# Padding the product that subtracts the softmax maxima from 16 rows to 128

## What was changed

The maxima of a query tile are held in 128 columns of which 16 are written, the rest being zero, so that the transposes give 128 rows, and the constant matrix has 128 rows, of which those past the sixteenth are zero. The buffer of the maxima is set to zero once in each layer, and VectorE waits for that before the first maxima. The constant grows from 38.5 KB to 308 KB in DRAM.

```diff
-        indt = sb("indt", [16, KC * FK], U16)
+        indt = sb("indt", [P, KC * FK], U16)
...
-        mx = ar.take([GT, H], BF16)
-        mxT = ar.take([2, GN], BF16, 16)
+        mx = ar.take([GT, P], BF16)
+        mxT = ar.take([2, GN], BF16)
...
-                    dst = ps[0:H, WF, :].bitcast(BF16)
+                    dst = ps[:, WF, :].bitcast(BF16)
                     for t in range(GT):
                         last = T.transpose(dst[:, t * P:(t + 1) * P], mx[:, t, :], idb)
...
-                A.copy(mxT[:, par, :], ps[0:H, WF, :].bitcast(BF16)[:, 0:GN]).then_inc(sem("mxT_ready"), 1)
+                A.copy(mxT[:, par, :], ps[:, WF, :].bitcast(BF16)[:, 0:GN]).then_inc(sem("mxT_ready"), 1)
...
                 prep(l)
+                V_.memset(mx, 0.0).then_inc(sem("mx_zero"), 1)
+                dve.wait_ge(sem("mx_zero"), l + 1)
                 for n in range(KC * GT):
                     maxima(NG * l, n, other=True)
...
-    ind = (np.arange(H)[:, None] == np.arange(KC * FK) // NK) * one_b
+    ind = (np.arange(P)[:, None] == np.arange(KC * FK) // NK) * one_b
```

## The program it belongs to

```python
x = x + jnp.tanh(g_xattn[0]) * _L0_xattn_ref(_layernorm(x, axis=-1), ctx_1024, ctx_1024, ...)
x = x + jnp.tanh(g_ffn[0]) * _L0_ffn_ref(_layernorm(x, axis=-1), ...)       # ternary weights
x = x + jnp.tanh(g_xattn[1]) * _L1_xattn_ref(_layernorm(x, axis=-1), ctx_1024, ctx_1024, ...)
x = x + jnp.tanh(g_ffn[1]) * _L1_ffn_ref(_layernorm(x, axis=-1), ...)       # 8 experts, top 2
# attention, 16 heads of 16:
attn = jnp.einsum('bhqd,bhkd->bhqk', q, k) * SCALE
attn = jax.nn.softmax(attn, axis=-1)
x = jnp.einsum('bhqk,bhkd->bhqd', attn, v)
```

## Where the time went without the edit

| | |
|---|---|
| median of 3 runs | 1322.38 us (1314.68 to 1322.69) |
| profiled execution | 1323.99 us, span 1321.7 us |
| busy: TensorE, VectorE, GpSimd, ScalarE | 1057.9, 948.1, 642.2, 580.4 us |
| the 16-row product (L492) | 160 products, 418 ns mean |
| a 128-row product of the slot (L489) | 160 products, 414 ns mean |
| transposes of the maxima (L447) | 64, 231 ns mean |

### One profiled run, no edit

How to read it: one execution, slowest core, us unless ns; L and a number is a source line. 1 busy time by engine, 2 the same in 40 slices (tenths; PEclk the granted TensorE clock), 3 DMA queues, 4 the chain that set the end, 5 groups by cost and what they waited for, 6 DMA issues and landing times.

```text
span 1321.7 us, 29720 instructions
## 1 busy us (share of the span) xinstructions
PE 1057.9 (80%) x9299; PEld 735.9 (56%) x9300; DVE 948.1 (72%) x2059; ACT 580.4 (44%) x995; POOL 642.2 (49%) x500
## 2 busy tenths in 40 slices
PE   5789999865655666899898723469999999999996
PEld 2334554432433342355455423358888888888886
DVE  6777887858888869677886589846666666666664
ACT  3334555526966983455554346223333333233321
POOL 5344655634544534456654555124444444445444
PEclk9668999876767776899998855569999999999998
DMA  7000000003011100000000067222222223332231
GB/s 251 1 0 1 2 0 0 1 23 127 33 48 48 48 1 0 1 1 1 1 0 1 2 221 254 52 66 41 43 40 48 45 43 48 48 48 45 45 47 17
DMA packets 49183, 57.71 MB, mean 44 GB/s; under 512 B 10643, under 2 KB 43797, under 8 KB 48997
## 3 DMA queue, kind: packets, MB, share of 16 engines
q0 software_dynamic: 15168, 19.50, 9.2%
q1 hardware_dynamic: 28580, 29.07, 7.0%
q10 hardware_dynamic: 5376, 8.39, 1.8%
HBM read 40.02 MB, written 18.74 MB: 44 GB/s over the span
## 4 chain that ended last, share of the span: by engine, by line
PE 56%; DVE 26%; issue 7%; ACT 6%; POOL 3%; DMA 1%; DVEq 1%; POOLq 0%; SPq 0%; ACTq 0%
PE ps L721 16%; PE ps L735 15%; DVE WE L1056 4%; DVE area L1103 4%; PE ps L492 3%; PE ps L506 3%; PE ps L438 2%; PE ps L489 2%; PE ps L491 2%; PE ps L490 2%; PE ps L472 2%; PE ps L394 1%; PE ps L709 1%; ACT WE L858 1%; DVE WE L1039 1%
## 5 line engine op out<-in xcount | busy, mean ns | idle before, releaser
L946 ACT ACTIVATE X<-ps,b1t 128x256 f32<-128x256 f32 x312 | 130.7, 470 | 330.8 <-PE ps L721 330.8
L1671 POOL DMA_INDIRECT out<-area x78 | 129.6, 1661 | 205.2 <-DMA out<-area 111.6
L721 PE MATMUL ps<-area,WE 128*128 128x256 f16 x1872 | 216.5, 276 | 5.7 <-DVE area L1430 3.4
L735 PE MATMUL ps<-WE,X 128*128 x1872 | 210.6, 273 | 0.0
L1577 POOL TENSOR_TENSOR area<-WE,area 128x512 f16<-128x512 f32 (+1 forms) x112 | 138.3, 1240 | 145.1 <-ACT WE L801 144.7
L721 PEld LDWEIGHTS ps<-area,WE 128*128 x1872 | 183.4, 99 | 35.6 <-issue 11.1
L735 PEld LDWEIGHTS ps<-WE,X 128*128 128x128 f16 x1872 | 181.6, 98 | 20.3
L798 ACT ACTIVATE area<-ps 128x512 f16<-128x512 f32 (+1 forms) x160 | 95.9, 599 | 157.9 <-PE ps L492 157.9
L1056 DVE TENSOR_REDUCE WE<-ps 128x8 bf16<-128x616 f32 x128 | 101.1, 795 | 48.4 <-PE ps L438 47.8
L1663 POOL DMA_INDIRECT area<-rows,area x82 | 83.7, 1020 | 65.2 <-DVE area L1466 30.3
L1449 DVE TENSOR_TENSOR X<-X 128x512 f16<-128x512 f32 x156 | 108.1, 693 | 5.4
(11 more groups left out here) (219 smaller groups left out, 1982.5 us busy)
## 6 DMA issues: line engine op xcount, KB each, us to landing
area<-ew SPq DMA_DIRECT2D x16, 512.0 KB, 3.8
area<-ew ACTq DMA_DIRECT2D x16, 512.0 KB, 5.4
rows<-area SPq DMA_DIRECT2D x8, 512.0 KB, 3.0
out<-X SPq DMA_DIRECT2D x8, 512.0 KB, 6.2
X<-x SPq DMA_DIRECT2D x3, 1024.0 KB, 11.7
area<-fw SPq DMA_DIRECT2D x2, 1024.0 KB, 11.5
area<-rows,area POOLq DMA_INDIRECT x82, 2.8
out<-area POOLq DMA_INDIRECT x78, 3.8
```

Of the source, the lines that this page charges most:

```text
L721: last = T.matmul(ps[:, H1 + q, (m % 2) * ST:(m % 2 + 1) * ST], lw, xsT[:, par, w, c, :], start=n == 0, stop=n == 5)
L735: last = T.matmul(ps[:, YB2[s_], 0:D], hid[:, par, w, m * ST + s_ * P:m * ST + (s_ + 1) * P], rw, start=n == 0, stop=n == 3 * MC - 1)
L946: last = A.activation(gel[:, q, v * ST:(v + 1) * ST], ps[:, 1 + q, v * ST:(v + 1) * ST], ACT.Gelu, bias=b1t[:, bass.ds(e * MC + 2 * q + v, ...
L1671: G.indirect_dma_start(out, bass.IndirectOffsetOnAxis(ap=scatter_now[:, par, s_:s_ + 1], axis=0), yb[:, par, s_, :], None, bounds_check=B ...
```

## Measured

Run time went down by 1.6%.

The changed kernel takes 1299.07 us (median of 4 runs, 1298.65 to 1301.45) against 1322.45 us, a ratio of 0.9841 with a 95% interval of 0.9803 to 0.9879: 23.4 us less. Its profiled execution took 1299.17 us, span 1297.1 us. TensorE is busy 1018.9 us (1057.9 before), VectorE 941.3 (948.1), ScalarE 581.6 and GpSimd 641.3.

A forecast was written before the change was run, and what follows sets the result against it. It took TensorE and VectorE to set attention's pace in turns. Of 32 us of gaps it credited 21 us, less about 1 us of additions: 20 us less, 1302 us, range 1288 to 1315.

The forecast's parts named there:

- the net of 20 us: Whole kernel: 21 us credited for removed gaps, less about 1 us of additions, gives 20 us less.
- the gaps around the 16-row product: Attention, TensorE: 0.63 us for two steps that should take 0.43, so 0.20 us a product, 160 products, 32 us gross.
- full rows hide the weight load: Attention, L492: with full rows its weight load is hidden like those of L490 and L491, instead of starting with the product.
- the type holds the load back: Rival at the bf16 product among f16 ones: type change keeps the bubbles, additions make it 1324 us; no separate chance given.
- two thirds of 32 us from the gaps: Attention: where VectorE ends the wait, sooner TensorE only waits longer, so 21 us of the 32 us gross is credited.
- the chain of waits: Attention, 140 to 250 us: runs mostly through TensorE's lines, VectorE's subtraction and maxima taking 13.2% and 12.5%.
- issue: Attention's chain of waits: L492 holds 7.5% and issue 10.1%, so most bubbles were taken to lie on it.
- the clock: Half-clock stretch from 82 to 88 us: fuller rows might bring the clock up sooner, a few microseconds more, not counted.
- 1 us for the additions: Two zero fills on VectorE and some 276 KB more constants in the opening load, together about 1 us added.

## Afterwards

### Why the prediction came out right, and which terms were off

The prediction was 1302 us, and 1299.07 us was measured; the net of 20 us was 23.4. The mechanism that it named, the gaps around the 16-row product, was there and went. Two terms of its sum were mis-sized and one was left out, and these errors nearly cancelled, so that the total came so close is in part luck. The experiments told of here are the changed kernel with one edit each; they ran on a second chip, where the kernel before took 1318.7 us. A half batch is 512 queries and holds ten of the products in question; the two attention layers have sixteen.

**The main cause.** The 16-row product stood in a stream of 128-row products. Its weights were loaded 0.31 us after its predecessor's start instead of with it, and its successor's another 0.32 us later, and the products started with their loads, 0.31 and 0.32 us apart, where 128-row products follow at 0.21. With the product's rows alone put back to 16, the changed kernel took 1323.6 us, 4.9 us more than the kernel before beside it, so the product's rows carry all of the gain. That gain has two parts: the gaps, 16 us, and time at half clock in the first and the last half batches of the attention layers, some 9 us. The larger constant took 5 us of it back.

**Right: full rows hide the weight load.** The prediction expected the load to run under the product ahead. In the changed kernel the load of this product starts with its predecessor at 173.84 us, and the product 0.22 us later. The Trainium skill ("TensorEngine Tiling (Array Packing)", Key Properties) says that changing the tiling mode drains TensorE. The 0.10 us on either side agree with that if 16 and 64 rows are another mode than 128; the profile does not show the mode.

**Failed rival: the type holds the load back.** The prediction feared that bf16 among f16 products, not the row count, made the gaps. The product is still bf16 and has no gap; with 64 rows it is bf16 and has both. So the row count makes them.

**Mis-sized: two thirds of 32 us from the gaps.** Ten products in a half batch with 0.20 us each are 2.0 us, but steady half batches became only 1.0 us shorter (27.2 to 26.2): half, not two thirds, 16 us over sixteen half batches, where the prediction credited 21. TensorE then waits more for VectorE's maxima: ahead of the score products for the maxima (L438) it sat idle 24.9 us after, 17.9 before. The prediction had read the chain of waits as running mostly through TensorE; of the lines that it lists, TensorE's make 39.2% and VectorE's 31.6%. It had also counted "issue" as room for the gaps, but with all gaps closed "issue" still held 9.9% of the chain (10.1% before). With all rows kept and a two-column 16-row product put ahead of each padded one, the gaps returned and the kernel took 1315.0 us. Against the kernel with neither gaps nor the larger load (1294.1 us) that is 20.9 us more. With 16 rows put back the kernel took 4.9 us more than the kernel before; counted as the price of the larger load, that leaves 16 us for the gaps.

**Left out: the clock.** The prediction named a few microseconds if fuller rows brought the clock up sooner, and did not count them. At the first scores TensorE ran 9.7 us at half clock before, busy for 9.65 of them, and 3.4 us after. The larger part of this gain lies further on: layer 0's second half batch fell from 39.3 to 32.3 us while its granted clock rose from 0.70 to 0.89, and the seventh of layer 1 from 30.4 to 25.8 (0.89 to 1.00), where a steady one, at full clock in both, fell by 1.0. With the gaps put back but full rows these two took 32.5 and 27.0 us, with 16 rows put back 37.1 and 30.6, so the gaps do not explain them. From 1323.6 us (16 rows) to 1315.0 (full rows and gaps) the rows alone give 8.6 us. The mean granted clock was 0.871 to 0.888 (0.880 on average) in the ten runs with full rows and gaps, and 0.860 to 0.875 (0.867) in the 27 on that chip with 16 rows. With 64 rows and all gaps the kernel took 1317.9 us, 5.7 less than with 16. The Trainium skill ("TensorE: Matmul & The Clock Gate", Part 1) says that the gate follows how busy TensorE was. The opening of the changed kernel agrees, where the clock was at half after 2.9 us of idle time. At the first scores the busy time that the profile counts does not show it: TensorE was at half clock through those 9.7 us, busy for 9.65 of them.

**Mis-sized: 1 us for the additions.** The 308 KB constant, loaded ahead of others that ScalarE waits for, put the opening 5.7 us later. ScalarE's first step came at 11.7 us, not 9.8; TensorE idled 2.9 us instead of 0.7, and its next products ran at half speed. With zeros written on the chip and 16 rows loaded, the first copy of the maxima was back at 43.5 us (43.1 before, 48.8 with the change) and the kernel took 1294.1 us, 0.9811 of the kernel before. The interval of that ratio overlaps that of 0.9841, so the gain of some 4 us rests on the traces as much as on the times: in the four with the larger load that copy came at 47.7 to 49.5 us. The zero fill of the maxima took 0.27 us a layer.

The sum, then, all from the second chip: 16 us of gaps and 9 us of clock, less 5 us in the opening, is 20 us, where 23.4 was measured on the first. The prediction's gaps were 5 us too high and its additions 4 us too low, and the uncounted clock gave 9 us. The kernel before varies by 9 us itself (1314.06 to 1323.25), so the shares hold to a few microseconds; between the traces with 16 rows put back and with full rows and gaps, the seven half batches between copies of the maxima in each layer differ by 12.1 us together (405.25 and 393.12) where the medians of the times give 8.6. Not settled is how the granted clock depends on the rows: 64 rows shortened the half-clock stretch at the first scores to 4.7 us, but in layer 1 the 64-row kernel's attention (240.0 us) was no shorter than the 16-row one's (239.4), and its mean granted clock (0.865 to 0.873) was no higher.

### What to carry to other kernels

A small product inside a stream of full ones can cost more than its columns: read the start-to-start distances on both sides and where its weight load sits, not its duration (418 ns for the 16-row product, 414 for its neighbour). Zero rows made it uniform here at no TensorE time (395 ns), but fill them on the chip: loaded from DRAM they cost 4 to 5 us here, since they stood ahead of constants that the opening waited for. Where gaps close on an engine that shares the pace, do not count all of them: here half came back as time. And look at the granted clock of every stretch that a change touches, not only the first.

### What the runs showed of the hardware that was not expected

- Products of 64 rows paid the same gaps as those of 16 (0.31 and 0.32 us), while 104-row products among 128-row ones paid none that the trace shows: in the changed kernel twelve of them and the next product start 0.22 and 0.31 us after what is ahead (140.54, 140.76, 141.07 us), as twelve of 128 rows do (174.06, 174.27, 174.58 us).
- The granted clock stayed at half for 9.7 us of nearly unbroken work when the fourth product of each slot had 16 rows (9.6 in a second trace); with 64 rows it stayed 4.7 us, with 128 rows 3.4 us, and 5.4 with the gaps put back. Zeros in the added rows did not prevent the rise.
- The Trainium skill ("TensorE: Matmul & The Clock Gate", Part 3, The mechanism) says in its list of what overlaps that weight loads overlap running products only when their row groups differ; the sentence above that list also lets a load go ahead that targets the background weight buffer. Here loads overlapped products of the same 128 rows throughout (L492's load at 173.84 us under L491), and it was the load with another row count that did not (161.09 us, 0.31 after L491's start). The list's "only" does not hold here; the measurement decides.
- An idle stretch of 2.9 us in place of 0.7 in the opening was followed by half-speed products (1.99 us for four instead of 1.09), so 2 us of later data became 5.7 us.
